# ViT tower on one core: y sums of the scan layers placed in slots 4, 6, 0 and 2, the second group's embedding products at the end of the first period

**Trace summary.** The page is one execution under the profiler, slowest core; times in us unless marked ns, Lnnn a source line. Parts: engine busy times, 40 slices in busy tenths (PEclk is TensorE's granted clock), DMA queues, the critical chain, the costliest instruction groups (busy, mean ns, idle before and its releaser), DMA issues. The chain is left out here.

```text
span 4009.2 us, 81795 instructions
## 1 busy us (share of the span) xinstructions
PE 3572.3 (89%) x28641; PEld 1787.5 (45%) x28641; DVE 2817.8 (70%) x3987; ACT 2686.3 (67%) x4835; POOL 2210.2 (55%) x1604
## 2 busy tenths in 40 slices
PE   4899999999999999999999984899999999995998
PEld 2233333333333333333333321566666666664998
DVE  2688888888888988888898883244445444434666
ACT  1688888888888888888888862455555555542554
POOL 1577777777777777777777762023333333323444
PEclk8899999999999999999999985799999999977999
DMA  9654445555444555544455002011111111102332
GB/s 103 61 54 49 51 49 54 57 57 57 49 47 49 54 57 57 57 48 47 51 54 57 5 5 71 25 33 37 38 38 42 37 35 41 33 28 62 95 94 77
DMA packets 255080, 201.96 MB, mean 50 GB/s; under 512 B 47602, under 2 KB 245433, under 8 KB 254680
## 3 DMA queue, kind: packets, MB, share of 16 engines
q1 hardware_dynamic: 235368, 162.91, 33.6%
q0 software_dynamic: 12544, 28.69, 2.0%
q10 hardware_dynamic: 6768, 5.15, 0.5%
HBM read 156.29 MB, written 42.79 MB: 50 GB/s over the span
## 5 line engine op out<-in xcount | busy, mean ns | idle before, releaser
L421 POOL TENSOR_TENSOR hc<-h_ring,c_st 128x870 f32<-128x870 f32 x688 | 1289.4, 1879 | 573.1 <-DVE h_ring L413 493.3
L413 DVE TENSOR_TENSOR_SCAN h_ring<-a,dx_ps 128x870 f32<-128x870 f32 x688 | 1352.8, 1966 | 29.0 <-ACT a L398 5.5
L406 DVE TENSOR_TENSOR dx_ps<-dx_ps,b_st 128x870 f32<-128x870 f32 x688 | 727.3, 1057 | 311.3 <-PE dx_ps L304 311.2
L304 PE MATMUL dt_ps<-dt,spread 32*128 32x435 f32 x2752 | 815.0, 583 | 7.8 <-ACT a L398 6.2
L398 ACT ACTIVATE a<-dt_ps,a_neg 128x432 f32<-128x432 f32 x1376 | 772.1, 615 | 47.1 <-PE dt_ps L304 46.7
L304 PE MATMUL dx_ps<-dtx,spread 32*128 32x435 f32 x2752 | 694.1, 580 | 29.9 <-DVE h_ring L413 29.6
L1217 DVE TENSOR_REDUCE mx<-s_ps 128x4 f32<-128x580 f32 x320 | 243.9, 763 | 531.2 <-PE s_ps L1186 527.6
L304 PEld LDWEIGHTS dx_ps<-dtx,spread 32*128 32x128 f32 x2752 | 210.1, 185 | 474.1 <-issue 372.8
L388 PE MATMUL y_ps<-hc,gather 128*32 128x435 f32 x2752 | 340.8, 568 | 88.1 <-POOL hc L421 85.2
L1292 POOL TENSOR_TENSOR oT<-o_sb,rec 128x290 f32<-128x290 f32 x128 | 99.8, 802 | 480.1 <-ACT rec L1284 480.1
L304 PEld LDWEIGHTS dt_ps<-dt,spread 32*128 32x128 f32 x2752 | 290.7, 186 | 84.5 <-ACT a L398 69.1
(11 more groups left out here) (292 smaller groups left out, 5774.7 us busy)
## 6 DMA issues: line engine op xcount, KB each, us to landing
xg<-in_x_dram SPq DMA_DIRECT2D x387, 143.0 KB, 7.1
xg<-in_x_dram SPq DMA_DIRECT2D x387, 137.5 KB, 14.4
rows_c<-rows SPq DMA_DIRECT2D x152, 129.0 KB
h<-outb SPq DMA_DIRECT2D x43, 217.5 KB, 15.5
hT<-h SPq DMA_DIRECT2D x32, 290.0 KB, 3.0
hW<-h SPq DMA_DIRECT2D x32, 256.0 KB, 3.3
rows<-rows_b,where_int POOLq DMA_INDIRECT x160
out_dram<-res_c,target POOLq DMA_INDIRECT x152
```

What stands on the lines that cost most here:

```text
L304: return pe.matmul(out, spread[32 * r:32 * (r + 1), q, :, :].rearrange("d e n -> d (e n)"), src[32 * r:32 * (r + 1), :], start=True, stop= ...
L406: nc.vector.tensor_tensor(u.rearrange("p (k t) -> p k t", k=2), dx_ps[j % 2][:, :].rearrange("p (k t) -> p k t", k=2)[:, :, 0:T], b_st[l][ ...
L413: nc.vector.tensor_tensor_scan(h[r][:, :, :].rearrange("p k t -> p (k t)"), a[r][:, :, :, :].rearrange("p k g l -> p (k g l)"), u, 0.0, AL ...
L421: nc.gpsimd.tensor_tensor(hc[j][:, :, :], h[r][:, :, :], c_st[l][:, :].rearrange("p (o t) -> p o t", o=1).broadcast_to([P, 2, T]), ALU.mul ...
```

**Starting point.**

- time before, median of 3 runs: 4042.81 us (4027.09 to 4046.95)
- the profiled execution: 4010.98 us, span 4009.2 us
- PE busy / DVE / ACT / POOL, whole span: 89% / 70% / 67% / 55%
- 300 to 1300 us of the span (scan stage): PE, DVE, ACT, POOL busy: 916.83, 883.91, 831.89, 737.31 us, PEclk 0.98
- 1300 to 2200 us (scan stage): PE, DVE, ACT, POOL busy: 826.64, 794.29, 749.24, 661.70 us, PEclk 0.98
- DVE scan L413 x688: 1352.8 us busy, mean 1966 ns
- DVE product L406 x688: 727.3 us busy, mean 1057 ns
- POOL product L421 x688: 1289.4 us busy, mean 1879 ns

**Computes.**

```python
patches = x.reshape(B, C, PW, P1, PH, P2).transpose(0, 2, 4, 3, 5, 1).reshape(B, PW * PH, P1 * P2 * C)
out = jnp.concatenate([cls, jnp.einsum('bnp,dp->bnd', patches, W) + b], axis=1) + pos_emb
...
h_in = x                                            # layer norm of the embedded tokens
for i in range(2):
    A = -jnp.exp(A_log[i])                          # 128 channels x 16 states
    Bm = h_in @ W_B[i] + b_B[i]
    Cm = h_in @ W_C[i] + b_C[i]
    dt = jax.nn.softplus(h_in @ W_dt[i] + b_dt[i])
    a = jnp.exp(dt[..., None] * A)
    u = (dt * h_in)[..., None] * Bm[:, :, None, :]
    _, h = jax.lax.associative_scan(_combine, (a, u), axis=1)      # h[t] = a[t] h[t-1] + u[t]
    y = jnp.einsum('bln,bldn->bld', Cm, h) + D_skip[i] * h_in
    y = jax.nn.gelu(y, approximate=False) @ W_mix[i] + b_mix[i]
    y = (y - mean(y)) / jnp.sqrt(var(y) + LN_EPS) * ln_g[i] + ln_b[i]
    h_in = h_in + y
return h_in @ W_dec + b_dec
```

**Patch.** The four `sum_two` calls of a period were in slots 4, 5, 7 and, in the period after it, slot 1. They are now in slots 4 and 6 and, in the period after it, 0 and 2. In slot 2 the sum stands ahead of the embedding products. In the first period, which has no scan, TensorE's products of the second group move from slot 3 to slot 7, ScalarE's copy of their result from slot 5 to slot 7, and the columns of the third group that ScalarE copied in slots 6 and 7 are copied behind it.

```diff
         def copied_in(r, j):
 
             g = r // 2 + 2
-            return [(g, es) for slot, es in COPIES[r % 2] if slot == j and g < ngroup]
...
+            return [] if r == 0 else [(g, es) for slot, es in COPIES[r % 2] if slot == j and g < ngroup]
...
                     if j == PAIRS - 1 and pre is not None:
                         spread_dt(pe, pre[0], pre[1], 0)
-                    if post is not None and j == 1:
-                        sum_two(pe, post[1], 6)
+                    if post is not None and j in (0, 2):
+                        sum_two(pe, post[1], 4 + j)
                     if pairs is not None and j == 4:
                         begin_y(pe, *pairs)
                         sum_two(pe, pairs[1], 0)
-                    if pairs is not None and j in (5, 7):
-                        sum_two(pe, pairs[1], j - 3)
+                    if pairs is not None and j == 6:
+                        sum_two(pe, pairs[1], 2)
...
-                    if r == 0 and j == 3:
+                    if r == 0 and j == 7:
                         pe.wait_ge(emb_read, 1)
                         embed(pe, 1, None, range(HALF_E))
                     if emb is not None and j == 2:
...
-                    if r == 0 and j == 5:
-                        take_embedded(act, 1, None)
...
+                    if r == 0 and j == 7:
+                        take_embedded(act, 1, None)
+                        copy_columns(act, 2, range(HALF_E // 2))
                     for g, es in copied_in(r, j):
                         copy_columns(act, g, es)
```

More of the change, by code:

```diff
@@ L605, in copied_in @@
             g = r // 2 + 2
-            return [(g, es) for slot, es in COPIES[r % 2] if slot == j and g < ngroup]
-        def parts_before_y(emb):
-            return parts_done(ngroup - 1) if emb is None else part_of(*emb) + 1
+            return [] if r == 0 else [(g, es) for slot, es in COPIES[r % 2] if slot == j and g < ngroup]
         def pairs_before(pre, pairs):
```

**Outcome.** Faster: a run takes 3.3% less time than it did.

| | median | runs |
|---|---|---|
| before | 4038.2 us | 4 (4027.09 to 4046.95) |
| after | 3908.59 us | 4 (3887.67 to 3919.07) |

The ratio is 0.9674, with a 95% interval of 0.9623 to 0.9725, or about 130 us less. The forecast was 3998 us with a range that ended at 3960 us: right in direction, but a third of the gain was forecast.

What follows compares the result with a forecast made beforehand. VectorE was taken to pace the scan stage, waiting for TensorE's spreading. Saving 1.03 us in each of 43 layer-1 periods, 44 us, with other terms left uncounted, gave 3998 us, range 3960 to 4032 us.

Steps and rivals of the forecast that it cites:

- the place and the kind of cost: Slot 7, layer 1: TensorE's 1.03 us idle before the sum delays decoder products and slot 0's spreading, for which VectorE waits.
- the size of that term: Slot 7's wait before the sum of pairs 4 and 5: 1.03 us in each of 43 layer-1 periods, 44 us.
- the low clock: Decoder products behind slot 7: starting earlier, they might give 10 to 30 us more in some periods.
- VectorE's waits of 3.14 and 1.48 us: Slot 0's spreading behind the decoder products: VectorE waited 3.14 us, and 1.48 us two periods later; TensorE's idle is on the path.
- The step that failed: Slots 0 to 3: TensorE works unbroken, so the moved 0.94 us sum returns before the embedding products, growing VectorE's 0.59 us wait.
- Slot 2's lack of room: Slot 2: a bigger pile may take back 10 to 30 us; no room in slots 0 and 2 was the slower case's condition.
- The start: Start of the kernel: gives at most 3 us, as ScalarE's copies wait there for the images.

**Why the prediction was right on the place and wrong on the size.**

**The main cause of the gain is one of the three moved sums.** The sum of pairs 4 and 5 stood in slot 7 in front of the three decoder products and of the spreading for the next slot 0, on which VectorE waited. With this sum alone moved behind slot 0's spreading the kernel took 0.9652 of the time before (0.9611 to 0.9693); the whole change gives 0.9674 (0.9623 to 0.9725). From slot 7's last spreading to slot 0's TensorE took 5.19 us in the mean before and takes 2.32 us now, and a double period of the scan stage (one period of each layer) went from 54.09 to 51.16 us. 43 of them would make 126 us, an estimate; the last scan began 116 us earlier, and 130 us were measured for the whole kernel.

**Right: the place and the kind of cost.** The prediction said that VectorE paces the stage, that it waits for TensorE's spreading, and that the wait for GpSimd in slot 7 is in its way where the decoder products stand. In the trace before TensorE ran these products in the order of the program, and the sum, whose input was late, held those behind it whose input was there: TensorE idled 1.03 us in front of the sum at 1240.68 us, and the first decoder product began at 1241.80 us, 3.02 us after GpSimd's normalised value was ready (1237.66 to 1238.78 us). With the sum behind them that product began 0.79 us after the value was ready (1238.91 against 1238.12 us), with no wait of its own.

**Wrong: the size of that term.** It was put at 1.03 us for each of 43 places, 44 us in all. Measured were 2.87 us less from spreading to spreading, 2.81 us of them in three parts:

- the wait for GpSimd, 1.03 us in every one of 35 places, which was the only part counted: 44 us;
- the sum's own time, 0.87 us from its start to the first decoder product at full clock: 37 us;
- the low clock (0.50 granted), which the prediction had at 10 to 30 us for the decoder products but left out of its sum. In 18 of 35 places TensorE ran at full clock and took 4.28 us from spreading to spreading; in the other 17 it took 6.16 us. That is 0.91 us in the mean, 0.24 us of it in the sum and 0.67 us in the decoder products.

Double periods at the low clock took 54.99 us in the mean, those at full clock 52.87 us. 17 of 35 were of the slow kind, so the low clock cost 1.03 us in the mean, about 44 us in 43 double periods, an estimate. VectorE's waits of 3.14 and 1.48 us for slot 0's spreading, which the prediction gave side by side, are one place of each kind: from spreading to spreading TensorE took 5.92 us at 0.50 in the first and 4.27 us at 1.00 in the second, 1.65 us of the 1.66 us between the two waits. At full clock a double period went from 52.85 to 50.90 us with this one sum moved, 1.95 us, near the 1.90 us of the first two parts. With all three sums moved it was 51.24 us, so the other two moves gave nothing or took a little back.

With the sum left in slot 7 but put behind the decoder products, the wait and the low clock went and the sum's time stayed in front of slot 0's spreading. The kernel took 0.9747 of the time before (0.9704 to 0.979), 102 us less (84 to 119), somewhat more than the 88 us of wait and clock, though the interval holds both. A reason for more shows in the trace: ScalarE had the decoder products' result sooner, slot 1's spreading held TensorE for 1.39 us instead of 1.97 us, and VectorE's mean wait of 0.57 us in slot 3 went. So of the 0.87 us of the sum, some 0.3 us were left as a loss: a double period took 51.17 us, against 50.90 us with the sum in slot 0. By the ratios the two differ by 0.95% or 38 us, by the start of the last scan by 15 us (2345.36 against 2330.60 us); their intervals nearly touch, and how much the place behind slot 0's spreading is worth beyond that behind the decoder products stays rough.

**The step that failed** was the sentence that TensorE works without a break from slot 0 to slot 3, so that a sum moved behind slot 0's spreading returns in front of the embedding products. It did not return: with this sum alone moved, slot 3's spreading began 9.69 us after slot 0's, against 9.66 us before, with the sum now between them, and VectorE's mean wait in slot 3 went from 0.57 to 0.24 us. A busy row was read as work. Slot 1's spreading held TensorE for 1.96 us, from its first product to the next thing in the program, and was shown as busy throughout (3.83 us busy in the 3.83 us from slot 0's spreading to the sum); the same eight products take 0.95 us in slot 0. The second microsecond was a wait for ScalarE to free the PSUM buffers of dt; ScalarE itself had waited 4.43 us for the decoder products. With one more product put into slot 0 of the kernel before, 0.74 us of work, slot 1's spreading shrank to 1.23 us, VectorE's wait in slot 3 stayed at 0.57 us, and a double period at full clock took 52.84 us against 52.85 us; the ratio was 1.0033 (0.9999 to 1.0067). The room was there, and the sum now fills it: slot 1's spreading takes 1.13 us in the mean.

**What looked like gain and was none.** TensorE's wait in front of the mix product, 72.6 us in 1900 us, fell to 5.9 us with the change. With the sum of pairs 6 and 7 alone moved into slot 2 it fell to 9.5 us as well, and the kernel was no faster: ratio 1.0034 (1.0003 to 1.0065). The clock does not hide a gain there, as double periods at the low clock took 54.61 us with it and 54.48 us before. That wait came behind slot 3's spreading and was over before VectorE needed the next; the sum now lies in front of slot 3's spreading, where VectorE's mean wait rose from 1.04 to 2.77 us in the parity without decoder products, and the waits in slots 2 and 5 go instead. Slot 2's lack of room, feared in the prediction, is half true: about 0.79 us more work there in each of 82 periods cost 27 us (18 to 35), not 65. Having seen the trace after, I first took the vanished wait for a part of the gain, and that was wrong.

**The start** was put at 3 us at most, and gave nothing: with it left as before, the ratio was 0.9686 (0.9633 to 0.9738). The scans begin 8.7 us earlier and then wait for the images, since the second scan waited 12.32 us for a decay that stood behind ScalarE's copies, which had waited 12.37 us for the images' transfer.

**What stays open** is why only half of the decoder groups of the kernel before ran at the low clock (17 of 35 over 1.4 us), though the waits in front of them were the same (0.42 and 1.03 us). No run changed the clock alone: with pairs 6 and 7 moved the wait of 1.03 us stayed and all 35 ran at 0.50, but the waits in slots 2, 3 and 5 changed too. The 44 us for it come from the two kinds of double period in one trace. The part behind the scans took 24 us more in the profiled execution after than in that before, with the same instructions there, so the whole times of single executions do not carry a difference of that size.

**What to carry to other kernels.**

Where an engine runs its instructions in program order, as TensorE ran its products here behind the wait of 1.03 us, price an instruction that waits at everything between the last thing done on time and the next thing that the pacing engine needs: the wait, the instruction's own time and, where the trace shows one, a clock that falls behind the wait (to 0.50 of full speed in 17 of 35 places here), not the wait alone. Then move it behind that thing, into a slot where the engine is only nominally busy: a group of products that lasts longer than its like elsewhere (1.96 us against 0.95 us) can hold a hidden wait, and here it took in other work for nothing. A large total of waits on an engine that does not pace the stage is no gain until the instruction behind the wait is one that the pacing engine waits for. Where a repeated piece has two lengths (3.14 and 1.48 us of the same wait), sort its places by granted clock before a mean is priced.

**What the runs showed of the hardware.**

In the place shown, TensorE's granted clock fell from 1.00 of full speed to 0.50 behind the wait of 1.03 us in slot 7, and was back at 1.00 at 1245 us, while TensorE was busy without a break from 1240.68 us on. The stretches of the kernel before; columns are the stretch in us, its length, busy us of TensorE, granted clock, DMA share and GB/s:

```profile
1238.00:1240.00 2.00, 1.65 (x8) 1.00 0.00 0
1240.00:1241.00 1.00, 0.32 (x4) 1.00 0.00 0
1241.00:1242.00 1.00, 1.00 (x9) 0.61 0.00 0
1242.00:1243.00 1.00, 1.00 (x2) 0.50 0.00 0
1243.00:1244.00 1.00, 1.00 (x2) 0.50 0.00 0
1244.00:1245.00 1.00, 1.00 (x3) 0.68 0.00 0
1245.00:1246.00 1.00, 1.00 (x6) 1.00 0.00 0
```

The values 0.61 and 0.68 are of stretches that hold both: in pieces of 0.2 us the clock was 1.00 up to 1241.2 us, 0.57 in the next piece and 0.50 from 1241.4 to 1244.6 us, then 0.89 and 1.00.

Before it fell, TensorE had idled 0.42 us in front of slot 7's first spreading, stretched the second over 1.42 us and idled 1.03 us. The idle 1.03 us alone is not what does it: behind the same 1.03 us the clock stayed at 1.00 in 18 of 35 places, and 34 waits of 1.14 us in front of the mix product were followed by products of 0.97 us at a granted clock of 1.00. But without it the clock did not fall: with the sum behind the decoder products, the 0.42 us and the 1.42 us were there as before, and none of 37 first decoder products took over 1.4 us; the clock was 1.00 in all 37. With only the sum of pairs 6 and 7 moved, 35 of 35 took over 1.4 us, at 0.50, against 17 of 35 before. The mean granted clock of the scan stage went from 0.98 to 1.00 with the change.
